# Two steps of a layer norm sooner, a quarter of a projection and a load later, in a schedule by turns

### What does this kernel compute?

```python
x = x + tanh(g_xattn[0]) * L0_xattn(_layernorm(x), ctx_1024, ...)
x = x + tanh(g_ffn[0]) * L0_ffn(_layernorm(x), ...)
x = x + tanh(g_xattn[1]) * L1_xattn(_layernorm(x), ctx_1024, ctx_1024, mask, ...)
x = x + tanh(g_ffn[1]) * L1_ffn(_layernorm(x), ...)
x = x + tanh(g_xattn[2]) * L2_xattn(_layernorm(x), ctx_1024, ...)
x = x + tanh(g_ffn[2]) * L2_ffn(_layernorm(x), ...)
x = x + tanh(g_xattn[3]) * L3_xattn(_layernorm(x), ctx_1024, ...)
x = x + tanh(g_ffn[3]) * L3_ffn(_layernorm(x), ...)     # six inner layers

def _layernorm(x, axis=-1, eps=1e-05):
    m = jnp.mean(x, axis=axis, keepdims=True)
    v = jnp.var(x, axis=axis, keepdims=True)
    return (x - m) / jnp.sqrt(v + eps)
```

### Which lines change?

In units 1 to 5, 10 and 11, ln2 goes from turn 25 to 24, ln3 from 27 to 25, the last quarter of va from 24 to 26, and the loads of context and weights from 25 to 27. In the norm ahead of layer 0's feed-forward (four times), ln3 goes from turn 48 to 47.

```diff
     def forward0(t0, b):
-        norm(t0, ("f0", b), (41, 43, 44, 46, 48))
+        norm(t0, ("f0", b), (41, 43, 44, 46, 47))
...
         if n:
-            steps(t0, "va", [u + (k,) for k in range(KT // 2)], (11, 15, 19, 22) if among else (18, 20, 22, 24))
+            steps(t0, "va", [u + (k,) for k in range(KT // 2)], (11, 15, 19, 22) if among else (18, 20, 22, 26))
         if n + 1 < len(UNITS):
             after = UNITS[n + 1]
             if after[1] == 0:
-                put(t0 + 25, ("wl", f"L{after[0]}_att"))
-            put(t0 + 25, ("cx", after))
-            norm(t0, after, (35, 36, 37, 39, 40) if among else (19, 21, 22, 25, 27))
+                put(t0 + 27, ("wl", f"L{after[0]}_att"))
+            put(t0 + 27, ("cx", after))
+            norm(t0, after, (35, 36, 37, 39, 40) if among else (19, 21, 22, 24, 25))
             project(t0, after, (41, 44, 45, 46, 50, 51) if among else range(34, 46, 2))
```

### What did one profiled run look like?

How to read it: one execution, slowest core, us unless ns; L and a number is a source line. 1 busy time by engine, 2 the same in 40 slices (tenths; PEclk the granted TensorE clock), 3 DMA queues, 4 the chain that set the end, 5 groups by cost and what they waited for, 6 DMA issues and landing times.

```text
span 4810.6 us, 92444 instructions
## 1 busy us (share of the span) xinstructions
PE 4596.1 (96%) x34664; PEld 2926.9 (61%) x34664; DVE 3581.0 (74%) x6388; ACT 3131.2 (65%) x7744; POOL 2592.3 (54%) x2346
## 2 busy tenths in 40 slices
PE   6999999999999999969999999999999999999998
PEld 2333333334444343337788888888888888888886
DVE  4777666766675757858878887888788888887885
ACT  3666566555555555547777777777777777777773
POOL 3222211212121222138888788787888887887873
PEclk8999999999999999989999999999999999999999
DMA  5323323332222323211111111111111111111110
GB/s 122 64 51 62 72 40 62 70 63 47 57 40 60 68 40 69 44 34 51 44 38 39 40 40 36 40 41 38 38 46 37 41 35 41 40 36 38 39 44 31
DMA packets 178924, 233.05 MB, mean 48 GB/s; under 512 B 29648, under 2 KB 121424, under 8 KB 178256
## 3 DMA queue, kind: packets, MB, share of 16 engines
q1 hardware_dynamic: 178480, 227.14, 20.9%
HBM read 150.09 MB, written 32.51 MB: 38 GB/s over the span
## 4 chain that ended last, share of the span: by engine, by line
PE 66%; DVE 12%; ACT 9%; POOL 7%; issue 5%; DMA 1%; SPq 0%; DVEq 0%; ACTq 0%; POOLq 0%
PE psum L1449 13%; PE psum L1493 11%; PE psum L541 5%; PE psum L527 5%; PE psum L506 5%; PE psum L1535 3%; PE psum L1501 3%; PE psum L488 2%; DVE maxes L731 2%; PE psum L1525 2%; PE psum L1516 2%; PE psum L530 2%; POOL stats L1818 2%; ACT lprobs L1760 2%; PE psum L496 2%
## 5 line engine op out<-in xcount | busy, mean ns | idle before, releaser
L941 ACT ACTIVATE probs<-psum 128x1024 f32<-128x1024 f32 x610 | 621.2, 1023 | 454.4 <-PE psum L527 265.3
L731 DVE TENSOR_REDUCE maxes<-psum 128x1 f32<-128x1024 f32 x512 | 617.9, 1215 | 288.5 <-PE psum L506 285.0
L1818 POOL TENSOR_TENSOR stats<-stats,minus_half 128x8 f32<-128x8 f32 x384 | 687.1, 1789 | 32.0
L1760 ACT ACTIVATE lprobs<-psum,small_stats,stats 128x128 f32<-128x128 f32 x1536 | 689.2, 480 | 20.8 <-DVE small_stats L1649 19.9
L1493 PE MATMUL psum<-wqkv_hi,xs_hi 128*128 128x512 f32 (+1 forms) x1536 | 546.4, 356 | 17.1 <-POOL xs_lo L1805 16.1
L1814 POOL TENSOR_TENSOR lwork<-lwork 128x512 f32<-128x512 f32 x384 | 504.8, 1315 | 74.0 <-DVE lwork L1633 73.9
L527 PE MATMUL psum<-stack 98*128 98x512 bf16 x1536 | 502.5, 384 | 22.9 <-DVE maxes L731 12.2
L1493 PE MATMUL psum<-wqkv_hi,xs_lo 128*128 128x512 f32 (+1 forms) x1536 | 519.1, 338 | 0.0
L1493 PE MATMUL psum<-wqkv_lo,xs_hi 128*128 128x512 f32 (+1 forms) x1536 | 519.0, 338 | 0.0
L506 PE MATMUL psum<-stack 96*128 96x512 bf16 x1536 | 471.9, 384 | 33.4 <-ACT probs L938 10.0
L728 DVE CUSTOM_DVE_ANT_0 psum<-psum,mask_by_query 128x1024 f32<-128x1024 f32 x256 | 314.7, 1230 | 221.4 <-PE psum L506 219.8
(11 more groups left out here) (244 smaller groups left out, 11420.2 us busy)
## 6 DMA issues: line engine op xcount, KB each, us to landing
mixed_vals<-vals SPq DMA_DIRECT2D x672, 64.0 KB, 2.0
stack<-k_parts SPq DMA_DIRECT2D x288, 128.0 KB
staged<-in_quads SPq DMA_DIRECT2D x144, 256.0 KB, 3.1
k_parts<-parts SPq DMA_DIRECT2D x48, 384.0 KB, 2.9
stack<-q_parts SPq DMA_DIRECT2D x288, 64.0 KB
staged<-in_w SPq DMA_DIRECT2D x54, 256.0 KB, 3.0
ctx<-in_ctxT SPq DMA_DIRECT2D x24, 512.0 KB, 5.0
q_parts<-parts SPq DMA_DIRECT2D x24, 384.0 KB, 3.4
```

Source lines behind the costliest of these rows:

```text
L731: ins = vector.tensor_reduce(to, pair(("M", u)), AX.XY, ALU.max)
L941: scalar.activation(probs[:, i % 6, :, :], pair(("E", u)), ACT.Exp).then_inc(S_["E_act"], 1)
L1760: ins = scalar.activation(pr[:, h, :], scores(u)[:, h % 2, h // 2, :], ACT.Exp, bias=st[:, 4 + h:5 + h], scale=y[:, h:h + 1], accum_out=st ...
L1818: pool_step(gpsimd.tensor_tensor(st[:, 8:16], st[:, 0:8], minus_half[:, :], ALU.pow))
```

### What were the times without the change?

| | us |
|---|---|
| time, median of 3 | 4814.63 |
| lowest and highest | 4811.34, 4816.82 |
| the profiled execution's own time | 4811.86 |
| its span | 4810.6 |
| TensorE busy | 4596.1 (96%) |
| VectorE busy | 3581.0 (74%) |
| ScalarE busy | 3131.2 (65%) |
| GpSimd busy | 2592.3 (54%) |
| TensorE busy in the 156 us from 180 us | 149.50 |

### What happened to the run time?

The edit hardly moved the run time (-0.15%).

| | before | after |
|---|---|---|
| median of 17 runs each, us | 4812.96 | 4804.81 |
| lowest and highest, us | 4805.47, 4821.7 | 4801.06, 4810.49 |
| profiled execution's span, us | 4810.6 | 4803.7 |
| TensorE busy, us | 4596.1 | 4591.3 |

The ratio of after to before is 0.9985, with a 95% interval of 0.9978 to 0.9991: faster by 8.15 us of the medians, by 4.3 to 10.6 us by the interval (4812.96 x 0.0009 and x 0.0022). One slow execution of the kernel before (7952 us, at a granted clock of 0.717) is in the median of 4810.62 us that the last two experiments are set against, and not in their ratios.

The account below looks back on a forecast made before the run. The prediction took TensorE to set the pace, with only short waits to win: 4814.6 - 10.8 (waits removed) + 7.2 (values' projection) + 2.6 (ln3 behind GpSimd) = 4813.6, stated as 4813 us, range 4805 to 4821.

Parts of the forecast that it names:

- TensorE sets the pace, and only waits can be won: Where the change acts, TensorE is busy nearly throughout; no instruction is removed and only short waits can be won.
- The wait of the output projection goes: First output projection (L550), waiting for ln3's psum bank: 9.5 us in 6 places goes with ln3 two turns sooner.
- Most of it comes back ahead of the values' projection: Values' projection (L496), one turn behind ln3 on the same bank: 1.0 to 1.4 us in 6 places, mean 7.2 us.
- the two terms of the forecast: Added waits: values' projection behind ln3, 7.2 us in 6 places; ln3 behind GpSimd's power, 0.2 to 0.3 us each.
- ln3 waits for GpSimd's power, 2.6 us in 11 places: ln3 one turn behind ln2, a 1017 ns GpSimd power between: 0.2 to 0.3 us in each of 11 places.
- The wait ahead of the maxima's transpose, 1.3 us, goes: Feed-forward norm, transpose of the maxima (L516): 1.3 us in 4 places goes with ln3 one turn sooner.
- The later load costs nothing: Context load two turns later: it still has time to land before its first use; no term in the sum.
- The sum, 4813 us: Whole kernel: 4814.6 - 10.8 + 7.2 + 2.6 = 4813.6, a little less where waits overlap; stated as 4813 us.
- within 0.2%, as forecast: Whole kernel's time: within 0.2% of before, chance 0.88; faster by more 0.08, slower by more 0.04.
- The rival: Turn 24's reciprocal precedes ln2's addition: ln3 waits about 1 us in seven places, projection still 1.76; about 4819 us, no separate chance.

Follow-up runs that it names:

- the last two experiments: Against the kernel before: ln2 and ln3 alone sooner in six units, ratio 1.0001; last quarter of the values' projection and the loads alone later, ratio 0.9987.

### Why was the prediction right in direction and too small?

The main cause of the faster time is the wait of TensorE for the psum bank behind the norm's last multiplies on VectorE. Before, the output projection waited 1.22 to 1.76 us there in six of the twelve units (a unit is the work of one layer for one batch, in 64 turns), 9.5 us in all. After, two shorter waits stand in its place (0.62 us ahead of the norm's last transposes, ln3, and 0.51 us ahead of the values' projection in four units, 0.19 and 0.18 us in two), 5.3 us in all. That is 4.2 us less. In four units one pair of score matmuls also takes 0.60 us in place of 0.86, which makes 1.0 us; what it had waited for isn't named by the trace. Together these are the 5.26 us by which the stretches around the change (turn 17 to turn 33) are shorter, 0.84 to 0.90 us in each unit, when the clock's part is taken off. With the change in four units alone, those four were shorter by 3.47 us; with it in the other two alone, those two by 1.78 us: 5.25 us together. One norm step a turn sooner ahead of the feed-forward gave 1.88 us, alone as in the full change. Unit 0, where the norm moved too, lost 1.0 us, with a wait of 1.54 us ahead of ln3: its power on GpSimd began only when another GpSimd instruction of 1.27 us had ended. (Against the six kernels that left unit 0 as it was, whose stretch there took 30.1 to 30.6 us, the loss is 1.0 to 1.5 us.) That makes 5.26 + 1.88 - 1.0 = 6.1 us, inside the interval of the measured 8.15 us (4.3 to 10.6). What is over that is not settled; part may be the clock (below).

Point by point:

- **TensorE sets the pace, and only waits can be won: right.** The busy time of unit 1's stretch went from 39.82 to 39.64 us, its length from 42.18 to 41.28.
- **The wait of the output projection goes: right.** The row of 9.5 us is gone.
- **Most of it comes back ahead of the values' projection, 7.2 us by the estimate, and ln3's own waits for GpSimd come on top: wrong, and this is the step that made the forecast too small.** Ahead of the values' projection 2.4 us came back. Both waits of the six units together are 5.3 us, where the two terms of the forecast give 8.6 (7.2 and six times 0.24). The estimate took ln3 and its next user of the bank for a pair that costs about the same wherever it stands. The wait isn't a property of that pair: it is how far VectorE lags when ln3 comes. Before, the multiplies began 1.91 us behind the transposes, with a maximum's reduce left over and a reciprocal of 0.94 us in front of them; after, 0.75 us behind transposes that were themselves 0.62 us late, so 1.37 us behind the time at which TensorE was ready for them. With the reciprocals alone put one turn sooner, the wait fell from 1.76 to 0.95 us. With only the values' projection put in turn 26 and the loads in turn 27, it fell to 0.96 us, as TensorE's 1.99 us there let VectorE catch up.
- **ln3 waits for GpSimd's power, 2.6 us in 11 places: too low.** The row went from 2.3 to 6.7 us, so 4.4 us more, in 7 places more, 1.54 of it in unit 0; ahead of the feed-forward, four of the 11 places, there is no such wait. But in the six units a wait at that point isn't lost: while TensorE stood 0.62 us, VectorE worked off its queue in front of the multiplies, for which the next user of the bank would otherwise have waited. The two terms may not be added as if they were independent. The Trainium skill's "Perfetto Trace Analysis", section "GPSIMD Engine Instruction", says that spans of GpSimd in a profile are to be treated as unreliable. Here the end can be tested: the power ends by its row at 223.58 us and the transposes that wait for it start at 223.63, so this trace agrees with the span's end; its start, 222.56, is 0.08 us behind the end of the VectorE step that it waits for (222.38 + 0.10).
- **The wait ahead of the maxima's transpose, 1.3 us, goes: right, and a little small.** What was gained is 1.88 us. In three units the 0.21 us of this wait came back in a pair of score matmuls, and the gain of 0.4 us is a wait one step further on, of the feed-forward's first matmul, that fell from 0.58 to 0.17 us; in the fourth, a wait of 0.66 us went.
- **The later load costs nothing: borne out.** With only the values' projection and the loads moved, none of the six units is longer. The load by itself wasn't tried.
- **What the forecast left out.** The pairs of score matmuls (1.0 us), unit 0 (-1.0 us) and the clock had no term.
- **The sum, 4813 us, change of -1.6 us, range 4805 to 4821.** Measured 4804.81 us, 0.2 us below the lower bound. The sum starts from 4814.6 us, a median of three; the median of 17 is 4812.96, so 1.7 us of the distance lie in the base and not in the terms. The ratio of 0.9985 lies within 0.2%, as forecast, and the direction was right; the size was off by a factor of five (8.15 us of the medians for 1.6). The rival, that ln3 waits 1 us in seven places and the projection still 1.76 us, about 4819 us (its own terms give 4814.6 + 7 - 1.3 = 4820.3), didn't happen: ln3 waits at most 0.62 us in the six units, and the projection no longer waits for these multiplies.

Both moves matter, and they don't add. In unit 1 the norm alone gave 0.71 us, the values' projection with the load alone 0.41, both 0.90; in unit 4 about 0.2, 0.69 and 0.84. The norm alone puts ln2 into one turn with the values' projection and pays 1.15 us for its additions; the other move clears that away. In time, the norm alone showed no gain: 4810.12 us against 4810.62, ratio 1.0001 (0.9992 to 1.0011). In its trace three of the six stretches hold a dip of the clock, and unit 0 lost 1.31 us.

**The clock is the part that the prediction left out.** In the trace of the kernel before, units 3 and 10 hold a stretch at half clock (1.2 in place of 2.4 GHz; a dip) that costs 1.7 us each, right behind the wait of 1.76 us. The trace after has neither. That is 3.4 of the 6.8 us between the two traces, and it was tempting to call the waits of 1.76 us the cause. The runs don't bear that out: with four other units changed, unit 3 kept its wait of 1.76 us, at 534.0 us in place of 537.8, and the clock stayed at 2.4 GHz; with the feed-forward norm alone changed, unit 3's wait at 537.5 us was followed by a dip and unit 10's wasn't; with the norm alone changed there were three dips and no such wait, but each stood behind a wait of 1.15 us. So a dip follows some of these waits and not others. Counted over the kernel before and three that kept some waits of 1.22 to 1.76 us, 3 of 18 such waits have a dip behind them. The Trainium skill's "TensorE: Matmul & The Clock Gate", section "What's actually happening", has the clock set by how busy TensorE was of late, over a window that runs on its own and doesn't start with the kernel. These traces agree in so far as the same wait with the same work around it met a dip at one time and none 3.8 us sooner. How many dips the other executions held stays open, since only one of each kernel was traced.

But nearly every execution has its mean granted clock on record, and it goes with the time: over 31 executions of the kernel before, a clock lower by 0.001 went with 2.8 us more. Against it (0.9888) the kernel with four units changed had a mean of 0.9897 and gained 7.1 us where its stretches give 3.5; the one with two units changed had 0.9894 and gained 3.6 us where they give 1.8. In the other comparison (before: 0.9889) the values' projection and loads alone had 0.9897 and gained 7.5 us where the stretches give 2.8, and the norm alone had 0.9883 and gained nothing. So the schedule does shift the clock, and by more than chance where four units were changed; which waits do it isn't shown. The full change had 0.9890 over its 17 executions, and the kernel before beside it has no clock on record; against 0.9888 and 0.9889, that would be worth 0.3 to 0.6 us, an estimate by the same 2.8 us. Most of the 2 us over the 6.1 stays unexplained.

### What carries over to other kernels?

A wait between two engines that pass a list in order is the lag of the slower one at that turn, not a fixed price of the pair of stages. So before pricing a move, write down for each turn what each engine has to do there, and see where the lag is when the moved stage comes: a stage that is heavy on the engine ahead and light on the one behind is worth something just before a handover, and a wait put a step earlier may pay for work that would be waited for later. Where the difference is some microseconds in thousands, cut the traces at markers that all kernels have. Where no dip fell in them and nothing ahead had changed, such stretches of the first part repeated to 0.1 us from kernel to kernel (the start, unit 0 and the last unit less well, to 0.5 us and more), while the 17 times of either kernel spread over 9 and 16 us.

### What was not expected of the hardware?

- One dip of TensorE's clock costs 1.7 us, as four 128x512 matmuls behind the wait took 3.61 us in place of 1.95. Dips in this kernel come and go with shifts of the schedule of a few microseconds, as told above; behind waits of 2.1 to 2.7 us for ScalarE near 1215 and 1635 us, all eight traces have one.
- Near 148 us a dip stands only in the two kernels in which unit 0's norm was moved (the full change, and the norm alone), and in none of the other six. In both it begins within 1 us behind a wait of 2.26 us of the score matmuls for ScalarE, but that wait stands in all eight traces, and the wait ahead of ln3 in unit 0 is 48 us earlier. No run isolated unit 0, so that its change is the cause is only argued.
